# Moving the sign passes of the feed-forward weights in a decoder layer, and splitting one block's softmax denominator

## The diff under test

The gate matrix's sign passes leave the loop over exponentials and follow all of them; its magnitude passes are spread to jobs 3, 9 and 15. The up matrix is made like the other two (magnitudes, scaling, sign), so loads of down wait for ScalarE. The third block's denominators take the last two jobs' probabilities straight by products (`PARTS` 2). The first cross output is issued in two halves around the second transposes. On ScalarE the work between the stages is put in a new order.

```diff
-SUMS_AT = [3, 7, 11]
-SIGNS_AT = [23, 26, 29]
+SUMS_AT = [3, 9, 15]
+SIGNS_AT = []
+PARTS = [1, 1, 2, 3]
...
 def denominators(c, part=0, parts=1):
-                    pe.wait_ge(sems["low_sum"], 2 * c + (2 if parts == 1 else 1))
-                    pe.wait_ge(sems["high_sum"], 2 * c + (2 if parts == 1 else 1))
+                    pe.wait_ge(sems["low_sum"], 2 * c + (1 if parts == 3 else 2))
+                    pe.wait_ge(sems["high_sum"], 2 * c + (1 if parts == 3 else 2))
...
-                    p = pt[(8 * c + 2 * part + 2 + strip // 2) % 8][:, cols] if part else psum[:, strip // 2, cols]
+                    p = pt[(2 * (part - parts) + strip // 2) % 8][:, cols] if part else psum[:, strip // 2, cols]
...
 # TensorE
-                if j == 16:
+                if j == 18:
                     sum_weights(0)
                 if j and j % 8 == 0:
-                    denominators(j // 8 - 1)
+                    block = j // 8 - 1
+                    for part in range(PARTS[block]):
+                        denominators(block, part, PARTS[block])
...
             cross_scores(3)
+            cross_out(0, range(4))
             cross_transposes(1)
-            cross_out(0)
+            cross_out(0, range(4, HP))
             cross_out(1)
...
 # ScalarE: rounded_signs, exponentials
-                act.wait_ge(sems["scaled"], 2 * n + quarter + 1)
+                act.wait_ge(sems["scaled"], 4 * n + quarter + 1)
...
-                               ).then_inc(sems["downed" if n else "gated"], 1)
+                               ).then_inc(sems[("gated", "ternary", "downed")[n]], 1)
...
+                    if j % 8 >= 6 and PARTS[j // 8 - 1] == 2:
+                        act.wait_ge(sems["den"], j // 8)
...
 # ScalarE, after the exponentials (rotary_high, second_xt, query_keys_high, latent_high, outputs_high
 # are new names for the copies that stood there before)
-            act.copy(wqr_hi[0][:, :], wqr0[:, :]).then_inc(sems["wqr_hi"], 1)
-            rounded_signs(0, 3)
+            rotary_high(0)
             act.wait_ge(sems["pv"], 4 * KC)
             act.wait_ge(sems["den"], KC)
-            signs_and_sums(1, 0)
-            act.wait_ge(sems["in_wqr1"], 16)
-            act.copy(wqr_hi[1][:, :], wqr1[:, :]).then_inc(sems["wqr_hi"], 1)
-            signs_and_sums(1, 1)
-            signs_and_sums(1, 2)
...
+            rounded_signs(0, 0)
+            rounded_signs(0, 1)
+            rounded_signs(0, 2)
+            rounded_signs(0, 3)
+            magnitudes(1, 0)
+            rotary_high(1)
+            magnitudes(1, 1)
+            second_xt(0)
+            second_xt(1)
+            magnitudes(1, 2)
+            latent_high(0)
+            second_xt(2)
+            second_xt(3)
+            query_keys_high()
+            magnitudes(1, 3)
+            latent_high(1)
+            outputs_high(range(HP))
+            rounded_signs(1, 0)
+            rounded_signs(1, 1)
+            cross_exp(0)
             magnitudes(2, 0)
-            cross_exp(0)
+            rounded_signs(1, 2)
+            cross_exp(1)
+            cross_evacuate(0)
             magnitudes(2, 1)
-            cross_exp(1)
+            rounded_signs(1, 3)
+            cross_evacuate(1)
             magnitudes(2, 2)
-            cross_evacuate(0)
-            cross_evacuate(1)
             cross_exp(2)
             magnitudes(2, 3)
             cross_exp(3)
...
 # VectorE (GpSimd's sum_probabilities has the same new return)
                 if n % 2:
+                    if PARTS[n // 2] == 2:
+                        dve.tensor_tensor(total, total, first, ALU.add).then_inc(sems["high_sum"], 1)
+                        return
                     step(dve.tensor_tensor(total, total, first, ALU.add))
...
+            normalise_heads(1)
+            sum_probabilities(4)
+            thresholds(0)
+            scaled(0, 0)
+            sum_probabilities(5)
+            scaled(0, 1)
+            normalise_heads(2)
+            scaled(0, 2)
+            sum_probabilities(6)
+            scaled(0, 3)
+            normalise_heads(3)
...
             thresholds(1)
             for quarter in range(2):
-                ternary(1, quarter)
+                scaled(1, quarter)
             mask_and_centre(0)
             rotate_queries(1)
             denominators(0)
-            ternary(1, 2)
+            scaled(1, 2)
             mask_and_centre(1)
             denominators(1)
-            ternary(1, 3)
+            scaled(1, 3)
```

More of the change, by code:

```diff
@@ L85 @@
 kv_ps kv kr_ps kr kd kT_ps kT vT_ps vT ak_ps ak ak_twice vo_ps vo
-signs magic wabs wtot_ps wtot scaled gated ternary downed
+magic wabs wtot_ps wtot scaled gated ternary downed
 smax_ps smax nms nmt_ps nmt st_ps probs low_sum high_sum pv den at wo_ps x1
@@ L901, in high_parts @@
                     act.copy(parts_of[j][:, odd, :], rot[:, 2 * odd, :]).then_inc(sems["rope_h"], 1)
[L903 to L915, removed]
             def magnitudes(n, quarter):
@@ L933, in rounded_signs, with rotary_high, query_keys_high, latent_high @@
                 act.activation(w, wst[:, cols], ACT.Sign, bias=unmagic[:, :], saturate=False
-                               ).then_inc(sems["downed" if n else "gated"], 1)
-            def signs_and_sums(n, quarter):
-                signs(n, quarter)
-                sums(n, quarter)
+                               ).then_inc(sems[("gated", "ternary", "downed")[n]], 1)
+            def rotary_high(n):
+                act.wait_ge(sems[f"in_wqr{n}"], 16)
+                act.copy(wqr_hi[n][:, :], (wqr0, wqr1)[n][:, :]).then_inc(sems["wqr_hi"], 1)
+            def query_keys_high():
+                act.wait_ge(sems["wo_ps"], NT)
+                act.wait_ge(sems["ak_twice"], 16)
+                for m in range(2):
+                    act.copy(ak_hi[m][:, :], (ak0, ak1)[m][:, :]).then_inc(sems["ak_hi"], 1)
+            def latent_high(half):
+                for m in range(2):
+                    act.wait_ge(sems["dq_ps"], 2 * half + m + 1)
+                    act.copy(qc[m][:, 256 * half:256 * half + 256], ps[:, 6 + m, 0:256]).then_inc(sems["qc"], 1)
+            def second_xt(t):
+                evacuate_xt(4 + t, 4 + t % 2, xT[:, :, t * P:(t + 1) * P])
+            def outputs_high(pairs):
+                for p in pairs:
+                    act.copy(vp_hi[:, p, :], vp[:, p, :]).then_inc(sems["vp_hi"], 1)
             def values(t):
@@ L1085, in _ @@
             act.wait_ge(sems["st_ps"], 2 * H)
-            act.wait_ge(sems["in_wqr0"], 16)
-            act.copy(wqr_hi[0][:, :], wqr0[:, :]).then_inc(sems["wqr_hi"], 1)
-            rounded_signs(0, 3)
+            rotary_high(0)
             act.wait_ge(sems["pv"], 4 * KC)
             act.wait_ge(sems["den"], KC)
-            signs_and_sums(1, 0)
-            act.wait_ge(sems["in_wqr1"], 16)
-            act.copy(wqr_hi[1][:, :], wqr1[:, :]).then_inc(sems["wqr_hi"], 1)
-            signs_and_sums(1, 1)
-            signs_and_sums(1, 2)
[L1096 to L1113, removed]
+            rounded_signs(0, 0)
[18 more added lines that the diff above has]
+            cross_exp(0)
             magnitudes(2, 0)
-            cross_exp(0)
+            rounded_signs(1, 2)
+            cross_exp(1)
+            cross_evacuate(0)
             magnitudes(2, 1)
-            cross_exp(1)
+            rounded_signs(1, 3)
+            cross_evacuate(1)
             magnitudes(2, 2)
-            cross_evacuate(0)
-            cross_evacuate(1)
             cross_exp(2)
@@ L1214, in thresholds @@
                 settle()
[L1215 to L1218, removed]
+                step(dve.reciprocal(wthr[:, n:n + 1], wsc[:, n:n + 1]))
                 settle()
[L1221 to L1226, removed]
             def scaled(n, quarter):
@@ L1312, in normalise_heads, with rotate_queries @@
                 dve.tensor_tensor(aT[:, c, :], ps[:, b, :], rcp[:, :], ALU.mult).then_inc(sems["at"], 1)
-            def rotate_queries(half):
+            def rotate_queries(half, pairs=range(HP)):
                 if half:
@@ L1318, in rotate_queries @@
                     dve.wait_ge(sems["in_rope_x"], 16)
-                for p in range(HP):
+                for p in pairs:
                     m = HP * half + p
@@ L1521, in _ @@
                     split_maxima(n // 16)
[L1522 to L1527, removed]
-                sum_probabilities(n)
[L1529 to L1533, removed]
+            for n in range(4):
+                if n == 2:
+                    normalise_heads(0)
+                sum_probabilities(n)
+                copy_outputs(4 + n)
+            normalise_heads(1)
[9 more added lines that the diff above has]
+            normalise_heads(3)
             for t in range(NT):
@@ L1687, in sum_probabilities @@
                     pool.wait_ge(sems["low_sum"], n)
+                    if PARTS[n // 2] == 2:
+                        pool.tensor_tensor(total, total, first, ALU.add).then_inc(sems["low_sum"], 1)
```

(1 more changed line is left out.)

## What the kernel has to compute

```python
# per core: x is 512 x 512, ctx is 64 x 512, seg holds 512 ids
x = x + self_attention(layernorm(x))        # 16 heads of 32, 8 key heads, rotary q and k, softmax over all 512 keys
x = x + cross_attention(layernorm(x), ctx)  # latent 128/192, 16 heads, 64 keys, rotary part of 64,
                                            # key k kept where seg - 8 <= k <= seg
x = x + ffn(layernorm(x))

def act_quant(x):
    scale = 127.0 / clip(max(abs(x), axis=-1), EPS)
    return clip(round(x * scale), -128, 127) / scale
def weight_quant(w):                        # ternary
    scale = clip(mean(abs(w)), EPS)         # a mean over the whole matrix
    return clip(round(w / scale), -1, 1) * scale
def h_bitlinear(x, w):
    return act_quant(fwht(x)) @ weight_quant(w).T
def ffn(h):                                 # gate, up: 2048 x 512; down: 512 x 2048
    return h_bitlinear(silu(h_bitlinear(h, gate)) * h_bitlinear(h, up), down)
```

## Where the time went without the edit

| what | value |
| --- | --- |
| time, median of 2 runs | 308.59 us (307.59 to 309.58) |
| the profiled execution: its time, its span | 307.23 us, 305.4 us |
| busy in the span | TensorE 93%, VectorE 80%, ScalarE 54%, GpSimd 42% |
| window 112 to 124 us: TensorE busy, granted clock, transfers | 8.91 us, 0.77, 241 GB/s |
| highest rate of transfers in a fortieth of the span | 336 GB/s |
| up quarters, 1,024 KB each: issue to landing, median | 5.9 us |
| down quarters, 1,024 KB each: issue to landing, median | 6.9 us |
| scaling of a quarter on VectorE (L1231), GpSimd adding beside it, at 112.91 us | 3.41 us |
| the same at 126.97 us, GpSimd idle | 1.27 us |
| comparison of an up quarter on VectorE (L1225), at 188.30 us | 2.26 us |

### One profiled run, no edit

The page is one execution under the profiler, slowest core; times in us unless marked ns, Lnnn a source line. Parts: engine busy times, 40 slices in busy tenths (PEclk is TensorE's granted clock), DMA queues, the critical chain, the costliest instruction groups (busy, mean ns, idle before and its releaser), DMA issues.

```text
span 305.4 us, 5154 instructions; the slowest of 8 cores (303.2 to 305.4 us)
## 1 busy us (share of the span) xinstructions
PE 282.8 (93%) x2032; PEld 210.2 (69%) x2032; DVE 245.5 (80%) x354; ACT 164.9 (54%) x207; POOL 128.5 (42%) x107
## 2 busy tenths in 40 slices
PE   6999999999799995999999999798999999797986
PEld 6888987865232331334899988677789999695554
DVE  2589789999568999637479998899976779999993
ACT  2541302223889678799475323532858434757661
POOL 2368400010356875335268953142110757595500
PEclk9799999999899997799999999999999999999999
DMA  7897999999970129494000804500000000000102
GB/s 180 293 320 156 201 221 180 243 326 336 332 246 3 26 71 259 150 250 142 2 3 11 264 2 137 137 2 0 1 2 2 3 0 2 2 2 0 36 1 103
DMA packets 14167, 35.49 MB, mean 116 GB/s; under 512 B 1760, under 2 KB 2656, under 8 KB 12864
## 3 DMA queue, kind: packets, MB, share of 16 engines
q1 hardware_dynamic: 13488, 34.05, 40.6%
q0 software_dynamic: 656, 1.11, 1.3%
HBM read 29.07 MB, written 1.05 MB: 99 GB/s over the span
## 4 chain that ended last, share of the span: by engine, by line
PE 58%; DVE 24%; ACT 6%; issue 5%; DMA 4%; POOL 3%; SPq 0%; DVEq 0%; ACTq 0%
PE ps L697 7%; DVE negmax L1257 5%; PE ps L529 5%; PE ps L568 5%; PE ps L542 4%; PE ps L599 3%; PE ps L709 3%; PE ps L511 3%; PE ps L414 2%; PE ps L501 2%; PE ps L584 2%; DMA wst<-in_downT 2%; PE ps L456 2%; ACT pt L957 2%; PE ps L559 2%
## 5 line engine op out<-in xcount | busy, mean ns | idle before, releaser
L1257 DVE TENSOR_REDUCE negmax<-ps 128x2 f32<-128x1024 f32 x32 | 38.0, 1220 | 2.6 <-PE ps L511 1.1
L957 ACT ACTIVATE pt<-ps 128x1024 f32<-128x1024 f32 x32 | 31.1, 1024 | 10.1 <-PE ps L529 10.0
L529 PEld LDWEIGHTS ps<-qs,ks 98*128 98x128 f32 x64 | 11.0, 202 | 21.3 <-ACT pt L957 15.8
L529 PE MATMUL ps<-qs,ks 98*128 98x512 f32 x64 | 22.3, 460 | 3.4 <-ACT pt L957 1.8
L511 PE MATMUL ps<-ks,qs 96*128 96x512 f32 x64 | 23.3, 448 | 0.0
L1004 ACT ACTIVATE sgate<-sg 128x512 f32<-128x512 f32 x16 | 10.1, 628 | 19.4 <-DVE sg L1402 19.3
L1700 POOL TENSOR_TENSOR psum<-pt,pt 128x1024 f32<-128x1024 f32 x4 | 10.0, 2502 | 24.3 <-ACT pt L957 13.7
L697 PE MATMUL ps<-fqT,up_w 128*128 128x128 bf16 x256 | 16.9, 219 | 3.0 <-DVE hid L1413 3.0
L1739 POOL TENSOR_TENSOR ex<-ex,xrec 128x1024 f32<-128x1024 f32 x4 | 11.5, 2879 | 18.7 <-DVE xrec L1364 18.7
L709 PE MATMUL ps<-had_sb,hid 128*128 128x128 f32 x128 | 17.8, 282 | 1.1 <-ACT hx L1011 1.1
L1759 POOL TENSOR_TENSOR hy<-hx 128x512 f32<-128x512 f32 x7 | 8.9, 1274 | 23.5 <-DVE hx L1423 23.5
(11 more groups left out here) (203 smaller groups left out, 810.0 us busy)
## 6 DMA issues: line engine op xcount, KB each, us to landing
wox_sb<-in_wox SPq DMA_DIRECT2D x8, 512.0 KB, 11.7
wst<-in_gateT SPq DMA_DIRECT2D x4, 1024.0 KB, 14.3
wst<-in_upT SPq DMA_DIRECT2D x4, 1024.0 KB, 5.9
wst<-in_downT SPq DMA_DIRECT2D x4, 1024.0 KB, 6.9
qs<-parts SPq DMA_DIRECT2D x24, 128.0 KB, 9.6
wuqT_sb<-in_wuqT SPq DMA_DIRECT2D x2, 768.0 KB, 11.5
ks<-parts SPq DMA_DIRECT2D x12, 128.0 KB, 8.3
xcur<-in_x SPq DMA_DIRECT2D x4, 256.0 KB, 4.8
```

Source lines behind the costliest of these rows:

```text
L529: mm = pe.matmul(ps[:, b0 + u, :], ks[0:98, pair, kt * P:(kt + 1) * P], qs[0:98, 2 * pair + u, :], start=True, stop=True)
L957: act.activation(pt[j % 8][:, :], ps[:, b0:b0 + 2, :].rearrange("p b q -> p (b q)"), ACT.Exp, scale=SELF_SCALE).then_inc(sems["probs"], 1)
L1257: dve.tensor_reduce(negmax[:, t, h:h + 2], ps[:, b0:b0 + 2, :], AX.X, ALU.max, negate=True).then_inc(sems["smax"], 1)
```

## Timing with the edit

New time over old: 1.0121, so slower.

The changed kernel took 312.65 us in the median of 14 runs (310.35 to 315.24), the kernel before 308.16 us (13 runs, 307.37 to 324.84): a ratio of 1.0121, with a 95% interval of 1.0083 to 1.0158, some 3.7 us slower. The ratios here leave out executions over 1.5% above the fastest of the same kernel or with one half of the chip slower at a lower clock (here the one of 324.84 us and four of the changed kernel, 314.96 to 315.24 us), while the medians are of all executions.

What follows compares the result with a forecast made beforehand. Two things were to act: the self-attention stall that the change relaxes and the queue of weight transfers that it pushes back. 308.6 - 4 + 5.5 + 1 - 2 = 309.1 us; predicted 309.0 us, range 304.0 to 313.5.

Steps and rivals of the forecast that it cites:

- the main cause: Between self- and cross-attention: the pushed-back queue of weight transfers lands the second rotary matrix at 143 to 147 us.
- Self-attention 4 us shorter: Third block: second addition (1.24 us) and one scaling (3.4) gone ahead of the sum, denominators 0.86 more; ends near 128.
- First transposed tile 5.5 us late: Output projection: ScalarE waits for the second rotary matrix, evacuates at 146.3 to 150; 4 us lost, some 1.5 more.
- the slow case: Transfers at 200 GB/s, GpSimd's rotary residues and statistics late, latent queries 6 us late: 315 us; over 2% slower: 0.10.
- TensorE idles some 5 us, which costs clock, about 1 us: Before the first transposed tile's evacuation: TensorE idles some 5 us, and the lowered clock adds about 1 us.
- Cross-attention 2 us shorter: Cross-attention: first evacuation of probabilities comes sooner, freeing 1.08 us of VectorE idling; 2 us taken off.
- the third and fourth up scalings: Cross-attention, VectorE: up passes of 2.26 us become scalings of 1.27 alone, 3.41 beside GpSimd; gain near zero.

## Afterwards

### Why the prediction was right, and where its terms were off

The prediction was 309.0 us, no change within 2%, in a range of 304.0 to 313.5; measured were 312.65 us, a ratio of 1.0121 (1.0083 to 1.0158). The range and the main cause held. The likeliest value was some 3.3 us low: it lay 0.4 us above the 308.6 us that I started from, and by the ratio the kernel became 3.7 us slower.

**The main cause: one 512 KB transfer behind three of 1,024 KB.** The change puts all gate sign passes behind the exponentials; each releases a quarter of `wst` for the up matrix, and the list of transfers has the second rotary matrix behind the third of those quarters. It was issued at 136.5 us and landed at 147.0, and stood in ScalarE's list ahead of the evacuation on which TensorE's next work depends. In the kernel before, the stretch between self- and cross-attention took 20.05 us, in the changed one 28.0. Issuing that matrix first, with nothing else altered, brought the stretch to 21.1 us and the kernel from 1.2% above the kernel before to 1.3% below it (306.82 us, ratio 0.9871, interval 0.9796 to 0.9946). So the move of the passes was not the harm; the order of the transfers behind it was.

**Self-attention 4 us shorter: the size held, 3.4 measured, with one term misplaced.** The forecast took 1.24 us from the second addition and 3.4 us from a weight scaling that would no longer stand ahead of the third block's sum. A slow scaling still stood there (2.85 us). What went were additions: 3.40 and 1.24 us on VectorE became one of 1.21. The long one had run beside GpSimd's second addition (115.38 to 118.57 us) and ended 1.07 us behind it, and the change takes that addition away too. The granted clock stays at 1.00 where its mean was 0.77. How much of the 3.4 us is due to the additions and how much to the sign passes was not separated. With the passes put back between the exponentials and the single addition kept, self-attention took 54.75 us against 49.79, more than the 53.23 before the change, since the threshold now comes later and ScalarE waits 2.10 us for it.

**First transposed tile 5.5 us late: right, 5.3 measured.** ScalarE was to wait for the matrix and to take its conversion and a magnitude pass ahead of the tile. The matrix was forecast to land at 143 to 147 us, the evacuation at 146.3 to 150; they came at 146.96 and 149.84, 5.3 us later than before, counted from the start of the output projection. Both lie at the late edge, since self-attention ended at 130.06 us and not near 128, 1.7 us of it the later start of the exponentials. GpSimd's share of the wait, named only in the slow case, is real: with the evacuations moved ahead of the matrix, the stretch still took 24.5 us, held by GpSimd's residue and the statistics behind it.

**"TensorE idles some 5 us, which costs clock, about 1 us": mis-sized, about 3.** This is the step of the sum that failed by most. The idle time was 4.98 us; the 32 latent products behind it took 6.55 us instead of 3.57, at a granted clock of 0.50, that is 1.2 GHz, from 150.55 to 156 us. The whole stretch lost 8.0 us where 5.5 + 1 were forecast. The Trainium skill's page "TensorE: Matmul & The Clock Gate" (Part 1) has the half rate as the state after idling, and the full rate once the engine has been busy again; the trace agrees (0.50 behind the wait, 1.00 again from 158 us). The price should have been read from a stretch at the lower level, such as the denominators that took 1.94 us instead of 0.86 in the kernel before.

**Cross-attention 2 us shorter: the size about right, 2.6 measured, for another reason.** I had taken the 2 us from an earlier evacuation, which would free 1.08 us of idling on VectorE, and had put the third and fourth up scalings at near zero, since a scaling beside GpSimd had taken 3.41 us. They took 1.19 and 1.20 us, against 2.26 each for the comparison that they replace: 2.1 us. With the up matrix made as before in the otherwise changed kernel, cross-attention took 61.85 us, against 62.26 in the kernel before and 59.69 in the changed one. So 2.2 us come from the scalings and 0.4 us from all the rest. The other seven cores of the kernel before had 61.7 to 61.8 us, so on them the rest gave nothing. That the sum came out near is luck: one reason was too dear and the other was put at nothing. Between the stages, where ScalarE has a second pass per quarter, making up as before cost another 3.2 us.

**Why some 3 us low, then.** The terms that I had give -4 + 5.5 + 1 - 2 = +0.5; the stretches give -3.4 + 8.0 - 2.6 = +2.0, and the 1.5 us between them is the lost stretch (8.0 against 6.5), with the slow products too cheap in it, as the other two differences, 0.6 us each, cancel. The other 1.7 us of the profiled spans lie ahead of the first exponential, which began at 80.3 us instead of 78.6; the feed-forward stretch is the same. Within one execution, with one program, the eight cores began their exponentials at 77.3 to 78.9 us in the kernel before, at 77.1 to 80.3 in the changed one and at 77.2 to 83.0 in the run with the matrix issued first. The slowest core is therefore in part the one that happened to start late. Why the cores start apart, and whether the move of the code widens it, was not tried and stays open.

### What to carry to other kernels

When a pass that frees a buffer is moved later, follow the list of transfers behind the one it frees: a small load that a whole stage needs may stand in line behind several large ones, and it can often go first, since its own condition may be met before theirs. Then follow who else has that load at the head of its list: here both ScalarE and GpSimd, so mending one of them gave back only half (3.5 us, against 7.0 with the load itself moved). And price a wait of TensorE with the slow products that follow it, not with the wait alone. When two traces are compared by stretches, look at all cores: the slowest ones here differed by 1.7 us ahead of the first exponential.

### What the runs showed of the hardware that was not expected

A VectorE scaling of 128x2048 f32 beside GpSimd was slow or fast by who started first. In self-attention of the changed kernel GpSimd was first; it ended its addition at 116.78 us (spans on GpSimd are rough), and the scaling begun at 115.01 us took 2.85 us, that is until 1.08 us after GpSimd's end:

```profile
114.15 2.63 POOL L1697 TENSOR_TENSOR psum<-psum,pt 128x1024 f32<-128x1024 f32 x1
```

In cross-attention the scaling began first:

```profile
186.02 1.19 DVE L1232 TENSOR_SCALAR wst<-wst,wthr 128x2048 f32<-128x2048 f32 x1
```

```profile
186.18 2.79 POOL L1750 TENSOR_TENSOR ex<-ex,xrec 128x1024 f32<-128x1024 f32 x1 [5.61 <-DVE xrec L1368]
```

It took 1.19 us, and it was GpSimd's product that took 2.79 us, where two without a scaling beside them took 3.76 together. The Trainium skill's page "SBUF — State Buffer" (Who interferes with whom) says that VectorE in its two-port modes, which a scaling can enter, contends with GpSimd for a shared pair of ports: whoever issues first has it for the whole instruction, and the other blocks. Both cases agree. A scaling of this kind is thus priced by its start against GpSimd's, not by whether the two overlap.
